# Feed-forward part: two products ahead of the last values, late norm on ScalarE, scales by GpSimd, another order of the last block

**Profiler page.** How to read it: one execution, slowest core, us unless ns; L and a number is a source line. 1 busy time by engine, 2 the same in 40 slices (tenths; PEclk the granted TensorE clock), 3 DMA queues, 4 the chain that set the end, 5 groups by cost and what they waited for, 6 DMA issues and landing times.

```text
span 466.0 us, 14879 instructions
## 1 busy us (share of the span) xinstructions
PE 414.7 (89%) x5918; PEld 280.2 (60%) x5918; DVE 390.0 (84%) x637; ACT 311.3 (67%) x357; POOL 77.5 (17%) x96
## 2 busy tenths in 40 slices
PE   0999986889999999999999999999999967798966
PEld 0656665466657666666665675676676634565654
DVE  4389999798977879779879779879779799999974
ACT  1446766465788756656765765765766567989876
POOL 2075555740000120020120020120020010000000
PEclk9999999799999999999999999999999997999999
DMA  7700020511111211211111111111111000010001
GB/s 228 185 1 1 1 70 2 206 43 41 59 46 37 70 37 37 69 37 37 61 45 37 58 43 42 58 37 48 37 35 37 1 2 3 0 42 29 25 23 69
DMA packets 27317, 22.54 MB, mean 48 GB/s; under 512 B 7217, under 2 KB 26741, under 8 KB 27253
## 3 DMA queue, kind: packets, MB, share of 16 engines
q1 hardware_dynamic: 25840, 21.59, 14.3%
q10 hardware_dynamic: 1412, 0.01, 0.2%
HBM read 6.91 MB, written 2.10 MB: 19 GB/s over the span
## 4 chain that ended last, share of the span: by engine, by line
PE 42%; DVE 25%; ACT 14%; issue 14%; SPq 4%; DVEq 1%; ACTq 0%
PE sc L1421 11%; DVE arena L673 9%; PE heads L1438 5%; ACT arena L1133 5%; PE heads L1439 4%; PE heads L1440 4%; PE by L1484 2%; ACT qq L1216 2%; PE heads L1301 2%; ACT qq L1208 2%; PE sc L1310 1%; PE sc L1581 1%; PE by L1598 1%; DVE arena L613 1%; PE sc L1542 1%
## 5 line engine op out<-in xcount | busy, mean ns | idle before, releaser
L1133 ACT ACTIVATE arena<-sc,kb 128x1024 f32<-128x1024 f32 x160 | 169.8, 1113 | 86.0 <-PE sc L1421 85.9
L673 DVE SCALAR_TENSOR_TENSOR arena<-arena 128x1024 bf16<-128x1024 f32 x160 | 193.7, 1245 | 33.7 <-ACT arena L1133 33.6
L1438 PEld LDWEIGHTS heads<-v,arena 128*128 128x128 bf16 x1280 | 117.4, 97 | 47.6 <-issue 37.9
L1438 PE MATMUL heads<-v,arena 128*128 128x65 f16 (+1 forms) x1280 | 132.1, 194 | 10.8 <-DVE arena L673 9.7
L1439 PE MATMUL heads<-v,arena 128*128 128x64 f16 (+1 forms) x1280 | 129.8, 195 | 0.0
L1440 PE MATMUL heads<-v,arena 128*128 128x65 f16 (+1 forms) x1280 | 129.2, 192 | 0.0
L1421 PE MATMUL sc<-qs,kst 64*128 64x512 f16 x960 | 119.8, 382 | 5.2 <-issue 4.1
L1440 PEld LDWEIGHTS heads<-v,arena 128*128 128x128 bf16 x1280 | 118.8, 99 | 0.0
L1439 PEld LDWEIGHTS heads<-v,arena 128*128 128x128 bf16 x1280 | 118.5, 97 | 0.4
L1421 PEld LDWEIGHTS sc<-qs,kst 64*128 64x128 f16 x960 | 41.6, 95 | 51.7 <-issue 12.2
L484 POOL TENSOR_SCALAR frs<-fmv 128x2 f32<-128x2 f32 x8 | 6.9, 868 | 162.3 <-DVE fmv L797 162.3
(11 more groups left out here) (207 smaller groups left out, 590.5 us busy)
## 6 DMA issues: line engine op xcount, KB each, us to landing
kst<-kk SPq DMA_DIRECT2D x80, 128.0 KB, 2.0
xs<-in_x SPq DMA_DIRECT2D x8, 256.0 KB, 6.9
qs<-qq SPq DMA_DIRECT2D x16, 128.0 KB, 2.1
out<-cbuf SPq DMA_DIRECT2D x7, 256.0 KB, 2.1
xs<-in_ctx SPq DMA_DIRECT2D x6, 256.0 KB, 7.3
xs<-in_L_ffn_w SPq DMA_DIRECT2D x1, 1024.0 KB, 5.4
cbuf<-in_L_ffn_w SPq DMA_DIRECT2D x1, 1024.0 KB, 7.7
arena<-in_L_xattn_W_kv SPq DMA_DIRECT2D x1, 512.0 KB, 5.7
```

Source lines behind the costliest of these rows:

```text
L673: e.scalar_tensor_tensor(out=rest[:, j, :, :], in0=prob[:, j, :, :], scalar=SHRINK, in1=probh[:, j, :, :], op0=ALU.mult, op1=ALU.subtract) ...
L1133: a_.activation(prob[:, j, :, :], sc[j % 2][:, :, :], ACT.Exp, bias=kb[:, bass.ds(i * QUAD + j, 1)]).then_inc(exp_done[j], 1)
L1438: t_.matmul(o, hi, row[:, 0:OW], start=first and sub == 0, stop=False, skip_group_check=True)
```

**Old kernel.**

| what | value |
|---|---|
| median of 3 runs | 468.29 us |
| the profiled execution's own time | 468.25 us |
| its span | 466.0 us |
| TensorE busy | 414.7 us (89%) |
| VectorE busy | 390.0 us (84%) |
| ScalarE busy | 311.3 us (67%) |
| GpSimd busy | 77.5 us (17%) |
| busy in 382 to 388 us: TensorE, VectorE, ScalarE | 2.59, 5.67, 4.19 us |
| busy in 418 to 424 us: TensorE, VectorE, ScalarE | 5.78, 5.86, 5.98 us |
| busy in 436 to 442 us: TensorE, VectorE, ScalarE | 5.78, 5.93, 4.90 us |
| busy in 454 to 460 us: TensorE, VectorE, ScalarE | 5.18, 4.34, 5.40 us |
| scale reciprocals of the first tiles of blocks 1 and 2 start | 414.34, 433.42 us |

**Task.**

```python
x = x + xattn(ctx, layernorm(x), mask)      # 4 heads of 64
h = bit_linear(layernorm(x), w1)            # 256 -> 1024
h = silu(depthwise_conv1d(h, conv_w, conv_b))   # 3 taps over tokens
x = x + bit_linear(h, w2)                   # 1024 -> 256

def act_quant(x):                           # inside bit_linear, one scale a token
    scale = 127.0 / jnp.clip(jnp.max(jnp.abs(x), axis=-1, keepdims=True), 1e-05)
    return jnp.clip(jnp.round(x * scale), -128, 127) / scale
```

**Modification.**

- `hidden(0, 0)` and `hidden(0, 1)` are issued inside the last quad of attention, ahead of its last two groups of values; on VectorE the first left taps move ahead of the last heads' weighing.
- The late norm is two ScalarE passes with a bias made by one small VectorE operation; it was two VectorE passes.
- For tiles 0 to 10 the clip and the inverse of the scale are made by GpSimd (a power of -1); tiles 11 to 15 keep VectorE's pair.
- The last block's fourth `silu` stands ahead of `whole(NF - 2, 2)`, its tiles use the transposition banks in the order 2, 0, 1, 2, and the order of the last lists differs on all three engines.
- `whole` of tiles 11 and 14 runs on VectorE.

Not in the cut below: semaphore names, one more constant in `shifts`, and the waits that follow from them.

```diff
...
-            return (n * FT + t) % 2 if n < NF - 1 else t % 3
+            return (n * FT + t) % 2 if n < NF - 1 else (2, 0, 1, 2)[t]
+        by_dve = [(NF - 2) * FT + 3, (NF - 1) * FT + 2]
+        def taken(m):
+            if m in by_dve:
+                return s[f"uq_late{by_dve.index(m)}"], 1
+            return s["uq_ready"], m + 1 - sum(k < m for k in by_dve)
         def turned_before(n, t):
             m = n * FT + t
-            return m - 2 if n < NF - 1 or t < 2 else m - 3
+            if n < NF - 1:
+                return m - 2
+            return (-1, m - 3, m - 3, m - 3)[t]
+        BY_POOL = (NF - 1) * FT - 1
+        def steps_before(m):
+            return m + max(0, m - BY_POOL)
...
+            def inverse_scale(m, t):
+                pool.wait_ge(s["scale_step"], steps_before(m) + 1)
+                g.tensor_scalar(fu[:, 1, t:t + 1], fu[:, 0, t:t + 1], QUANT_EPS, 1.0 / 127.0, ALU.max, ALU.mult).then_inc(s["scale_pool"], 1)
+                pool.wait_ge(s["scale_pool"], m + 1)
+                g.tensor_tensor(fu[:, 2, t:t + 1], fu[:, 1, t:t + 1], shifts[:, 3:4], ALU.pow).then_inc(s["uscale_ready"], 1)
             def scale_back(n, t):
                 m = n * FT + t
-                pool.wait_ge(s["scale_step"], 2 * m + 2)
+                if m < BY_POOL:
+                    inverse_scale(m, t)
+                else:
+                    pool.wait_ge(s["scale_step"], steps_before(m) + 2)
...
-            sums_inverted(NCH * HP - 1)
-            heads_weighed(NCH * HP - 1, NCH - 1, HP - 1)
...
-                dve.wait_ge(s["scale_step"], 2 * m + 1)
+                if m < BY_POOL:
+                    return
+                dve.wait_ge(s["scale_step"], steps_before(m) + 1)
                 e.tensor_scalar(fu[:, 1, t:t + 1], fu[:, 0, t:t + 1], QUANT_EPS, 1.0 / 127.0, ALU.max, ALU.mult).then_inc(s["scale_step"], 1)
-                dve.wait_ge(s["scale_step"], 2 * m + 2)
-                e.reciprocal(fu[:, 2, t:t + 1], fu[:, 1, t:t + 1]).then_inc(s["uscale_ready"], 1)
+                dve.wait_ge(s["scale_step"], steps_before(m) + 2)
+                e.reciprocal(fu[:, 2, t:t + 1], fu[:, 1, t:t + 1]).then_inc(s["uscale_late"], 1)
...
+            def whole(n, t):
+                m = n * FT + t
+                dve.wait_ge(s["uqt_ps"], m + 1)
+                dve.wait_ge(s["o_ps"], m - 1)
+                e.tensor_scalar(uq[t % 2], uqt[turned(n, t)], -HALF_AT, None, ALU.add).then_inc(taken(m)[0], 1)
...
-            def late_normed(i):
+            def late_shift(i):
                 b = NB - 2 + i
                 dve.wait_ge(s["rstd2_ready"], b + 1)
-                for t in range(2):
-                    c = 2 * i + t
-                    last = e.tensor_scalar(y_late[i][:, t, :], tile_of(b, t), fmv[:, c, 0:1], frs[:, 1, c:c + 1], ALU.subtract, ALU.mult)
-                last.then_inc(late_step[i], 1)
+                cols = slice(2 * i, 2 * i + 2)
+                e.scalar_tensor_tensor(out=fq[:, 1, cols], in0=fmv[:, cols, 0], scalar=-1.0, in1=frs[:, 1, cols], op0=ALU.mult, op1=ALU.mult).then_inc(late_step[i], 1)
             def late_largest(i):
-                dve.wait_ge(late_step[i], 1)
+                dve.wait_ge(late_normed[i], 1)
...
             left_taps(0, 0)
+            sums_inverted(NCH * HP - 1)
+            heads_weighed(NCH * HP - 1, NCH - 1, HP - 1)
             right_taps(0, 0)
...
             left_taps(0, 2)
+            late_shift(0)
             right_taps(0, 2)
-            late_normed(0)
             add_attention(NB - 1)
             row_stats(NB - 1, 2)
+            edge_taps(0, 2)
+            row_moments(NB - 1, 2)
             late_largest(0)
-            edge_taps(0, 2)
             late_scale(0)
-            row_moments(NB - 1, 2)
             left_taps(0, 3)
             late_inverted(0)
+            late_shift(1)
             right_taps(0, 3)
-            late_normed(1)
             late_largest(1)
             late_scale(1)
             late_inverted(1)
...
+                    if n == NF - 1 and k == FT - 1:
+                        edge_taps(n, k)
                     result_before(n - 1, k)
-                    if k == FT - 1:
+                    if n < NF - 1 and k == FT - 1:
                         edge_taps(n, k)
                     largest(n - 1, k)
                     if 0 < k < FT - 1:
                         edge_taps(n, k)
             largest(NF - 1, 0)
+            largest(NF - 1, 1)
+            whole(NF - 2, 3)
             result(NF - 2, 2)
-            largest(NF - 1, 1)
+            largest(NF - 1, 2)
             result(NF - 2, 3)
-            largest(NF - 1, 2)
             largest(NF - 1, 3)
-            for t in range(FT):
+            result(NF - 1, 0)
+            whole(NF - 1, 2)
+            for t in range(1, FT):
...
+            def late_norm(i):
+                b = NB - 2 + i
+                act.wait_ge(late_step[i], 1)
+                for t in range(2):
+                    c = 2 * i + t
+                    last = a_.activation(y_late[i][:, t, :], xs[:, b * 2 + t, :], ACT.Identity, scale=frs[:, 1, c:c + 1], bias=fq[:, 1, c:c + 1])
+                last.then_inc(late_normed[i], 1)
...
             late_heads_t(1)
             center(0, 4)
             center(0, 5)
+            late_norm(0)
             center(0, 6)
             silu(0, 0)
             silu(0, 1)
             center(0, 7)
             late_rounding(0)
+            late_norm(1)
             silu(0, 2)
             center(1, 0)
             late_rounding(1)
...
+                if n == NF - 1:
+                    break
                 whole(n - 1, 2)
                 center_ahead(n, 9)
                 silu(n, 3)
                 quantize(n - 1, 3)
                 center_ahead(n, 10)
                 whole(n - 1, 3)
+            silu(NF - 1, 3)
+            whole(NF - 2, 2)
+            quantize(NF - 2, 3)
             quantize(NF - 1, 0)
+            quantize(NF - 1, 1)
             whole(NF - 1, 0)
-            quantize(NF - 1, 1)
+            whole(NF - 1, 1)
             quantize(NF - 1, 2)
-            whole(NF - 1, 1)
             quantize(NF - 1, 3)
-            whole(NF - 1, 2)
             whole(NF - 1, 3)
...
+                if then is not None:
+                    then(n)
                 values(hp, n, i, 2, False, False)
                 return values(hp, n, i, 3, False, nxt is not None)
...
+            def first_products(n):
+                for j in (1, 3):
+                    pe.wait_ge(exp_done[j], n + 1)
+                    pe.sem_inc(s["passed"], 1)
+                hidden(0, 0)
+                hidden(0, 1)
...
-                hidden(0, 0)
-                hidden(0, 1)
...
+                        continue
                     if k > 0:
                         second_product(n - 1, k - 1)
                     elif n > 1:
                         second_product(n - 2, FT - 1)
             tokens_first(NF - 1, 0)
+            tokens_first(NF - 1, 1)
+            second_product(NF - 2, 2)
             hidden_first(NF - 2, 3)
-            tokens_first(NF - 1, 1)
-            second_product(NF - 2, 3)
             hidden_first(NF - 1, 0)
             tokens_first(NF - 1, 2)
+            hidden_first(NF - 1, 1)
             tokens_first(NF - 1, 3)
-            hidden_first(NF - 1, 1)
+            second_product(NF - 2, 3)
             second_product(NF - 1, 0)
             hidden_first(NF - 1, 2)
             second_product(NF - 1, 1)
             hidden_first(NF - 1, 3)
             second_product(NF - 1, 2)
             second_product(NF - 1, 3)
...
```

More of the change, by code:

```diff
@@ L162, in xattn_ffn @@
         edges = sb("edges", [P, J, 2], F32)
-        shifts = sb("shifts", [P, 3], F32)
+        shifts = sb("shifts", [P, 4], F32)
         arena = sb("arena", [P, 11268], F32)
@@ L232, in xattn_ffn @@
             rstd2_ready dq_ready xd_ps xd_ready h_ps edge_ps center_ready left_ready taps_done edge_step edge_done
-            u_ready row_step ut_ps scale_step scale_back uscale_ready uf_ready uqt_ps uq_ready o_ps res_ready pad_done passed""".split()
+            u_ready row_step ut_ps scale_step scale_pool scale_back uscale_ready uscale_late uf_ready uqt_ps uq_ready uq_late0 uq_late1 o_ps res_ready pad_done passed""".split()
         s = {n: sem(n) for n in names}
@@ L243, in xattn_ffn @@
         late_step = [sem(f"late_step{i}") for i in range(2)]
+        late_normed = [sem(f"late_normed{i}") for i in range(2)]
         late_inverse = [sem(f"late_inverse{i}") for i in range(2)]
@@ L442, in _ @@
             g.memset(shifts[:, 2:3], ROUND).then_inc(s["consts"], 1)
-            pool.wait_ge(s["consts"], 6)
+            g.memset(shifts[:, 3:4], -1.0).then_inc(s["consts"], 1)
+            pool.wait_ge(s["consts"], 7)
             def norm_scale(n, kind):
@@ L1205, in quantize @@
                 m = n * FT + t
-                act.wait_ge(s["uscale_ready"], m + 1)
+                if m < BY_POOL:
+                    act.wait_ge(s["uscale_ready"], m + 1)
```

(14 more changed lines are left out.)

**After the run.** Run time stayed within half a per cent, down by 0.19%.

| | before | after |
|---|---|---|
| median, 20 runs each | 468.72 us | 467.97 us |
| lowest to highest | 467.32 to 470.51 | 466.33 to 468.92 |
| ratio, 95% interval | | 0.9981 (0.9972 to 0.9990) |
| profiled execution, its span | 468.25, 466.0 us | 466.69, 464.9 us |
| median span (31 executions of a later series, 20 of this one) | 466.5 us | 466.2 us |

A forecast was written before the change was run, and what follows sets the result against it. The prediction took VectorE to set the pace in the last 100 us. Scales 2, early products 0.4, late norm -1 and tail 0.7 summed to 2.1 us less, 466.2 us, range 463.8 to 468.8 us.

The forecast's parts named there:

- VectorE sets the pace of the steady blocks: Steady four-tile blocks: eleven tiles lose VectorE's two small scale operations, gaining 0.7 us a block, about 2 us over 2.8 blocks.
- GpSimd's scale comes about 1 us later: Scales of eleven tiles: about 1 us later, but ScalarE starts quantization 1.0 us after the reciprocal, so the wait mostly fits.
- Two products ahead of the last values: End of attention: the two early products fill PE's 0.3 us stall before the last values, gaining 0.4 us.
- The late norm on ScalarE: Late rows: VectorE loses 1.3 us of work, but two ScalarE passes stand ahead, so the chain gets 1 us longer.
- The tail: Last block: last Silu put first starts about 1.4 us earlier; new order runs 15.7 instead of 15.0 us, 0.7 us remain.

**Why the gain was a third of the forecast.**

The forecast was 2.1 us, from 468.29 to 466.2 us; measured were 0.75 us, from 468.72 to 467.97 us, inside the range. The stretches named below are read between the same operations of the profiles; blocks are the feed-forward part's four groups of 512 tokens. Step by step:

- **VectorE sets the pace of the steady blocks, so its two small scale operations are worth 0.7 us a block, 2 us in all.** This step failed, and it was the largest term. The period stayed at 19.1 us (19.08 before, 19.11 after) where the forecast had 18.4. With the two operations left out of the kernel before, and a constant in place of the scale, it was still 19.08 us, and the stretch over two and a half blocks took 47.12 us instead of 47.13. VectorE was busy for 5.8 to 5.9 us of 6 and yet had no part in the chain of waits: that runs through ScalarE for the first part of a block and through TensorE's list of transposes and products for the second, after which ScalarE waits 1.17 us. The forecast took ScalarE's idle time, up to 1.4 us a block, as what relief of VectorE could win; most of it is this wait for TensorE. With three quarters of the edge products taken from TensorE the period fell by 0.44 us. The forecast read the busy share and did not read the chain, which was there in the profile before. The Trainium skill, page "Perfetto Trace Analysis", section "Identifying the Most-Contended Engine", says to find the most-contended engine, for VectorE, ScalarE and GpSimd by their occupancy, and to optimize it first. Here the measurement decides otherwise: from 400 to 448 us VectorE had the highest occupancy, 46.69 us of 48 against 45.15 of ScalarE, and relieving it by 0.3 us a tile gave nothing.
- **GpSimd's scale comes about 1 us later, and the wait mostly fits.** The delay was overstated, the conclusion right: ScalarE waits for GpSimd at none of the eleven tiles. In the tile read here the power took 0.56 us, the scale was ready 0.95 us after the reduction's end instead of 0.37 us, so 0.58 us later, and 0.46 us before ScalarE took it.
- **Two products ahead of the last values, 0.4 us.** Right: the stretch from the last masked product to the copy of the heads fell from 8.42 to 8.07 us, and with the products put back it was 8.42 us again.
- **The late norm on ScalarE costs 1 us.** Right in kind and nearly in size: the late stretch rose from 20.57 to 21.78 us, 1.21 us. With the norm alone back on VectorE it took 20.45 us, and the kernel took 466.65 us, 0.9963 of the kernel before on the same chip, against 0.9981 with the whole change. With the norm on ScalarE, VectorE saves 1.3 us there but then waits 1.15 us for a later centre and 0.78 us for the norm itself, while ScalarE's passes lie in the late rows' path.
- **The tail, 1.4 us won by the early Silu and 0.7 us kept.** Right in the changed kernel: the last block's first transposes start 1.53 us earlier against the quantization before them, and from there to the last result's start the new order takes 15.24 us instead of 14.46. Kept were 0.75 us, and 0.77 us with the norm back on VectorE. In two kernels with the new order and the scales of all tiles on VectorE nothing was kept: the last stretch took 19.21 us in both, against 19.15 us in the kernel before. In both the granted clock was at its lower level for a part of the time between 444 and 450 us (0.50 in single stretches of 2 us), where it was 1.00 in all others; in one of them 0.72 of the 0.81 us lost lie there. If the scales' move is what keeps the clock up, it has a worth here that the forecast did not name; one profile of each cannot tell.

The main cause of the small outcome is thus that the largest expected gain, 2 of 2.1 us, was never on the critical path: the block period stayed at 19.1 us with VectorE relieved. What the early products and the tail gain, 0.35 + 0.75 us, the late norm's move gives back, 1.21 us. From the last masked product of attention to the end of the span the changed kernel took 0.16 us longer in its profile, 104.37 against 104.21 us; with the norm alone back on VectorE it took 102.92 us.

Most of the 0.75 us that the medians show lies elsewhere: the time less the span fell from 2.25 to 1.80 us. The kernel before with only the change's fourth constant, which nothing reads, had 1.84 us. So about 0.4 us of the time outside the span go with that constant, and neither engine work nor its order has a part in them. Which of its two sides does it, the wider tile or the one more fill, was not tried. That kernel's whole time did not fall, though: 469.86 us against 469.27 us of the kernel before on the same chip (ratio 0.9987 to 1.0033), with a median span 1.05 us longer. So it is not shown that these 0.4 us are a gain of the whole. The rest is a fall of the median span by 0.3 us. The two profiles' stretches give +0.16 us instead; the spans of one kernel scatter by more than that (464.5 to 468.8 us before), so whether the span itself became shorter is open.

**What to carry to other kernels.**

A busy share of 97% does not put an engine on the critical path when three engines are all nearly full: read the chain of waits over one period of the loop, and count an engine's savings only if its lines stand in it. A cheap test is to leave the work out altogether; here the period did not move, and moving the work to GpSimd did not move it either. Work moved to a less busy engine is not free if it then stands in that engine's in-order list on a dependent chain: moving the two norm passes saved VectorE 1.3 us and lengthened the path by 1.2 us.

**What the runs showed of the hardware.**

The TensorE clock differs between executions of the same work. From 80 to 90 us, where the kernels are alike, the profiles show 0.66 (three of them), 0.83 (three) and 1.00 (two), that is, various shares of the 1.2 and 2.4 GHz levels; the same copy for the first finished rows then started at 188.2 to 188.4, 187.8 to 188.1 and 186.7 to 186.9 us. Between the kernel before and the changed one a copy of values at 75.8 us, ahead of that stretch, is 0.11 us apart, and the copy of the first finished rows 1.26 us. So 1.3 to 1.7 us of a difference between two profiles can stem from before the changed code, more than the whole effect here. The Trainium skill, page "TensorE: Matmul & The Clock Gate", section "What's actually happening", says that the rise of the clock at a kernel's start is run-variable; the profiles here show the same of a fall in the middle of a kernel.

Adding one constant at the start of the program took 0.4 us off the time outside the span, in every execution of the six kernels that have it (1.75 to 2.00 us, against 2.19 us and more without it), which is not shown to shorten the whole time. A power on one column of GpSimd took 0.56 us, against 0.71 us on two columns. Adding a constant to 128x1024 half-precision values out of PSUM took VectorE 0.69 us where ScalarE takes 1.11 us.
